# Pairwise field products: the next tile's x is loaded from ScalarE's queue at the fifth unit of a tile

**Profile.** The page is one execution under the profiler, slowest core; times in us unless marked ns, Lnnn a source line. Parts: engine busy times, 40 slices in busy tenths (PEclk is TensorE's granted clock), DMA queues, the critical chain, the costliest instruction groups (busy, mean ns, idle before and its releaser), DMA issues.

```text
span 1580.2 us, 23528 instructions
## 1 busy us (share of the span) xinstructions
PE 1297.5 (82%) x5984; PEld 971.6 (61%) x5984; DVE 1246.3 (79%) x1278; ACT 683.1 (43%) x1664; POOL 153.8 (10%) x71
## 2 busy tenths in 40 slices
PE   6678888888888888888888888888888888888887
PEld 4466666666666666666666666666666666666665
DVE  8978878777887778787778787778787778877787
ACT  6644443444433444433444433444434444333443
POOL 1001101011100011010111010111010111010110
PEclk9879999999999999999999999999999999999999
DMA  8879999999999999999999999999999999999998
GB/s 284 288 275 351 369 373 357 352 364 350 372 378 352 352 366 350 380 371 352 361 355 359 381 361 351 366 350 370 376 356 352 366 350 371 376 355 352 365 369 350
DMA packets 147472, 562.01 MB, mean 356 GB/s; under 512 B 16385, under 2 KB 16513, under 8 KB 143489
## 3 DMA queue, kind: packets, MB, share of 16 engines
q1 hardware_dynamic: 147456, 561.84, 91.9%
HBM read 41.68 MB, written 520.09 MB: 356 GB/s over the span
## 4 chain that ended last, share of the span: by engine, by line
PE 50%; DVE 17%; DMA 14%; issue 9%; ACT 8%; SPq 0%; ACTq 0%; DVEq 0%
PE products L361 45%; DVE stage L409 15%; DMA out<-stage 14%; ACT x_turned L291 8%; PE turned L342 5%; DVE w L387 2%; DMA x_rows<-x 0%; ACTq L287 0%; SPq L215 0%; ACT w L301 0%; SPq L199 0%; DVEq L402 0%; DVEq L405 0%; DVEq L179 0%; ACT x_parts L269 0%
## 5 line engine op out<-in xcount | busy, mean ns | idle before, releaser
L409 DVE TENSOR_TENSOR stage<-products,x_rows 128x896 f32<-128x896 f32 (+13 forms) x1216 | 1200.6, 1024 | 322.7 <-PE products L361 229.7
L361 PE MATMUL products<-w,x_turned 128*128 128x512 f32 (+7 forms) x4992 | 1222.6, 385 | 241.4 <-DVE stage L409 145.7
L361 PEld LDWEIGHTS products<-w,x_turned 128*128 128x128 f32 x4992 | 848.0, 198 | 526.7 <-DVE stage L409 344.9
L291 ACT ACTIVATE x_turned<-turned 64x256 fp32r<-64x256 f32 (+3 forms) x1536 | 575.1, 374 | 884.5 <-PE turned L342 836.5
L251 POOL TENSOR_TENSOR x_parts<-x_rows,x_parts 128x1024 f32<-128x1024 f32 (+1 forms) x65 | 153.1, 2355 | 1379.4 <-ACT x_parts L269 1379.4
L342 PE MATMUL turned<-identity,x_parts 128*128 128x128 f32 x992 | 196.8, 281 | 36.8 <-ACT x_turned L291 32.9
L342 PEld LDWEIGHTS turned<-identity,x_parts 128*128 128x128 f32 x992 | 133.0, 144 | 77.3 <-ACT x_turned L291 40.8
L269 ACT ACTIVATE x_parts<-x_rows 128x1024 fp32r<-128x1024 f32 (+1 forms) x65 | 68.0, 1047 | 2.4 <-DMA x_rows<-x 0.8
L387 DVE TENSOR_TENSOR w<-w_raw,w 64x512 fp32r<-64x512 f32 x62 | 45.7, 738 | 8.1 <-ACT w L301 6.8
L301 ACT ACTIVATE w<-w_raw 64x512 fp32r<-64x512 f32 x62 | 38.9, 628 | 3.1 <-DMA w_raw<-wt 1.8
L269 ACT ACT_TABLE_LOAD x1 | 1.3, 1283 | 0.7 <-PEq L428 0.7
## 6 DMA issues: line engine op xcount, KB each, us to landing
out<-stage SPq DMA_DIRECT2D x192, 480.0 KB, 6.9
out<-stage SPq DMA_DIRECT2D x160, 448.0 KB, 4.3
out<-stage SPq DMA_DIRECT2D x160, 416.0 KB, 3.2
out<-stage SPq DMA_DIRECT2D x64, 736.0 KB, 3.5
out<-stage SPq DMA_DIRECT2D x64, 672.0 KB, 3.5
out<-stage SPq DMA_DIRECT2D x64, 608.0 KB, 4.0
out<-stage SPq DMA_DIRECT2D x64, 512.0 KB, 3.5
x_rows<-x SPq DMA_DIRECT2D x31, 1024.0 KB, 6.8
```

Of the source, the lines that this page charges most:

```text
L291: nc.scalar.activation(x_turned[rows, g % XT_SLOTS, swapped, 0:n, :], turned[g % TURN_SLOTS][source, 0:n, :], COPY) \
L361: last = nc.tensor.matmul(slot[:, c:c + n], weights, w[:, wc:wc + n], start=(swapped == 0), stop=(swapped == 1))
L409: done = nc.vector.tensor_tensor(stage[:, u % STAGES, col:col + n], products[u % PSUM_SLOTS][:, col:col + n], x_rows[:, buffer, j * EMBED: ...
```

**Old kernel.**

| what | before |
|---|---|
| time, median of 3 | 1580.03 us |
| span of the profiled execution (the times of the three runs) | 1580.2 us (1580.17, 1579.92, 1580.03) |
| TensorE matmul busy | 1297.5 us, 82% |
| VectorE busy | 1246.3 us, 79% |
| ScalarE busy | 683.1 us, 43% |
| GpSimd busy | 153.8 us, 10% |
| DMA packets' time, share of 16 engines | 91.9% |
| bytes moved | 562.01 MB, mean 356 GB/s |
| chain that ended last | PE 50%, DVE 17%, DMA out<-stage 14%, issue 9%, ACT 8% |
| from issue to landing, median | x_rows 6.8 us; stores of 480 KB 6.9 us, of 416 KB 3.2 us |

**Reference program.**

```python
# feature_emb: (4096, 32, 64) f32,  W: (496, 64, 64) f32
PAIRS = list(combinations(range(32), 2))        # 496 pairs (i, j), i < j
v_i = feature_emb[:, idx_i, :]
v_j = feature_emb[:, idx_j, :]
proj = einsum('bpe,pfe->bpf', v_i, W)           # per pair: v_i @ W[p].T
return proj * v_j                               # (4096, 496, 64) f32
```

**Patch.** SyncE no longer issues the load of the next tile's x. ScalarE does, on its own queue, at the fifth unit (u = 4) of a tile, after it has waited, in all tiles but the first, until the tile before is finished.

```diff
+LOAD_X_AT = 4
...
         @block.sync
         def _(sp):
-            def load_x(t, buffer):
-                sp.dma_start(x_rows[:, buffer, :], x[bass.ds(t * P, P), :]).then_inc(x_landed[buffer], 16)
-
...
                     sp.dma_start(out[bass.ds(t * P, P), start:start + cols], stage[:, u % STAGES, 0:cols]) \
                         .then_inc(stored[u % STAGES], 16)
-                    if u == 0 and not last:
-
-                        load_x(t + 1, 1 - buffer)
...
         @block.scalar
         def _(act):
+            def load_x(t, buffer, first):
+
+                if not first:
+                    act.wait_ge(unit_done, (t - 1) * N)
+                act.dma_start(x_rows[:, buffer, :], x[bass.ds(t * P, P), :]).then_inc(x_landed[buffer], 16)
+
...
                     if first:
                         for k in chunks_asked_at(u):
                             round_w(k)
+                    if u == LOAD_X_AT and not last:
+                        load_x(t + 1, 1 - buffer, first)
                     if u == SPLIT_UPPER_AT:
                         split_high_half(t, buffer, 1, first)
```

**Outcome.** Slower: a run takes 1.0% more time than it did.

The kernel takes 1596.08 us (median of four runs, 1594.43 to 1597.59), before 1580.10 us; ratio 1.0101, 95% interval 1.0087 to 1.0115. It is 16 us slower, where 1534 us were forecast. The profiled execution took 1597.59 us, its span is 1595.8 us.

The account below looks back on a forecast made before the run. The prediction took output stores, through the five stage buffers, to bound the kernel where the change acts. Of about 3 us a tile, 1.5 us would come back, 31 x 1.5 = 46 us, giving 1534 us, range 1485 to 1579.

Parts of the forecast that it names:

- VectorE's one wait a tile: At unit 6 VectorE waits 2.66 us for unit 1's store, queued behind x; about 3 us a tile can come back.
- the 95 us reckoned as the most: Over 31 tiles, about 3 us a tile given back if the whole pause for the store behind x goes.
- The issue from ScalarE is free: ScalarE sits idle after its group 1 copies, so asking for x there, about 2 us later, costs nothing.
- While x is read the engines are 99% busy: During x's read of some 4.5 us, DMA engines show 99% busy at 205 to 307 GB/s; stores reach 420.
- The sum: Over 31 tiles, 1.5 us a tile comes back: 46 us, so 1534 us.
- the engines share their time: While x is read, stores are slowed for twice as long; some 0.7 us a tile comes back, 22 us.
- stores fill the gaps of the slow read: x costs about 2.5 us instead of 4.5; 2.5 to 3 us a tile come back, 78 to 95 us.
- something between: Between engines sharing time and stores filling x's gaps: 1.5 us a tile comes back, 46 us over 31 tiles.
- a delay of the request: x is asked for about 2 us later in each tile, once ScalarE is through with group 1.
- The strongest way to the other side: Two queues' packets slow each other, several stores land late, VectorE waits 0.6 us more a tile: 1599 us; any slowdown 0.14.
- The slower matmuls behind the wait: After the pause 12 matmuls take 4.25 us, elsewhere 2.98; VectorE's pace hides most, leaving 0.4 us a tile.

**Why the prediction was wrong.**

The main cause of the outcome: on its new queue the load of x is asked for 0.78 us ahead of the next store, and the 16 DMA engines then serve x alone, as they did when it stood on the stores' queue. In a stretch of 2 us in the middle of x they moved 58 packets of x and none of a store, at 238 GB/s (before: 59, none, 242 GB/s). The store behind x took 7.63 us on average (7.24 before), and VectorE waited for its buffer once in each tile, 87.7 us in all and 80.2 before. So nothing was gained. That 16 us were lost goes with a slower read of x itself (478 ns for a row of 8 KB in the median and 418 before); why it is slower stays open.

Where the 16 us sit, from the traces (the kernel with the old queue: x still issued by SyncE, one unit later than before; means over 28 tiles, the fourth to the 31st; "other steps" is the time from the end of unit 0 to the end of unit 13 less the wait):

| us | before | changed | old queue, one unit later | new queue, with the store of unit 0 | new queue, with the store of unit 2 |
|---|---|---|---|---|---|
| median time | 1580.1 | 1596.1 | 1582.9 | 1531.3 | 1550.1 |
| x asked for after the end of unit 0 | 0.73 | 1.83 | 2.03 | 0.18 | 2.58 |
| the next store asked for after x | same queue | 0.78 | same queue | 0.00 | 0.03 |
| wait for a store, a tile | 2.61 | 2.89 | 2.55 | 1.72 | 1.95 |
| other steps of units 1 to 13, a tile | 16.12 | 16.41 | 16.28 | 15.37 | 15.72 |
| time at the lower clock, a tile | 3.41 | 4.02 | 3.53 | 0.24 | 1.46 |
| units 14 to 29 and unit 0, a tile | 29.09 | 29.06 | 29.09 | 29.07 | 29.09 |

All differences lie in units 1 to 13. Changed less before is 0.28 us of wait and 0.29 us of other steps a tile; 0.57 x 30 = 17 us against 16 measured. In the last column 0.03 us is the mean of two kinds of tiles in turn, x 13 ns behind the store (waits of 1.69 us, no time at the lower clock) and x 80 ns ahead of it (2.21 us, 2.9 us at the lower clock).

Point by point:

- *VectorE's one wait a tile, for the store behind x, is the bottleneck there, and about 3 us a tile can be had.* Right in kind: with x in four quarters at four units the kernel took 1512.8 us, 67 us less than before. Of the 95 us reckoned as the most (31 x 3 is 93), some 70% were there; the waits for stores shrank to 59.5 us and no further.
- *The issue from ScalarE is free, and x is asked for about 2 us later, when ScalarE has finished its copies.* Free it was. But it went out while ScalarE was copying, 1.83 us after the end of unit 0 and 0.73 before, so 1.1 us later and not 2.
- *While x is read the engines are 99% busy.* The digit 9 of the profile, from which this was read, says 90% or more; in 2 us of that stretch it was 95%. The sum doesn't need it.
- *Either the engines share their time or stores fill the gaps of the slow read; something between, 1.5 us a tile, comes back.* This is the step that failed. Both cases took for granted that two queues are served side by side. Here x, asked for 0.78 us ahead of the store, had the engines to itself (58 packets of x and none of a store in 2 us), and instead of 1.5 us a tile coming back 0.57 us was lost. Whole loads of 1 MB shared the engines with a store only when both were asked for nearly together. The gap-filling is real, but it needs that: with x asked for in the same moment as the store of unit 0, 55 packets of x and 62 of the store went through in 2 us at 352 GB/s, and the kernel took 1531 us; with x held back to the store of unit 2, 0.75 us later than in the change, it took 1550 us. The trace of the kernel before couldn't show this, as it had one queue only. The prediction had a delay of the request in it, but didn't compare it with the moments at which SyncE asks for its stores.
- *The strongest way to the other side: 0.6 us more wait a tile, 1599 us.* The time was nearly met, by another road: the stores weren't slowed over several units; one store stood behind the whole of x, and half of the loss is the lower clock and what else goes slower behind the wait.
- *The slower matmuls behind the wait cost 0.4 us a tile.* Probably too small. With waits too short to bring the clock down (1531 us, lower clock in 0.24 us a tile) the other steps shrink from 16.12 to 15.37 us, 0.75 us a tile or 23 of the 49 us gained; how much of that is the clock alone no run separates. The Trainium skill says in TensorE: Matmul & The Clock Gate, HAM oscillation, of a matmul kernel that waits for a DMA in each round of its loop, that the matmuls of the next round start cold. This trace agrees: 0.69 of the clock in the 4.6 us behind the wait, 1.00 in the kernel of 1531 us.

Two rules of the Trainium skill bear on it. In DMA: Bandwidth & Descriptors, Issuing engines are not separate DMA queues, the Trainium skill says that DMAs issued from several engines run on the same 16 DMA engines and interleave, and that issuing on several saves only issue time. The changed kernel bears the second part out (1454 us of engine time with two queues, 1452 with one); the kernel of 1531 us doesn't, as x's packets took 106 us of the engines there and 128 in the changed kernel. In DMA: Bandwidth & Descriptors, Queues, rings and completion order, the Trainium skill says that a DMA engine takes its queues in turn, a whole packet of several descriptors from one before it goes to the next. The changed kernel fits that (58 rows of x and none of a store in 2 us). The kernel of 1531 us doesn't: there 48 rows of the store went first in every tile, three for each of the 16 engines, and then about one row of each in turn, 55 of x and 62 of the store in 2 us.

How much is place and how much is queue: with x on the old queue but one unit later the kernel took 1582.9 us, so the place costs 3 us and the queue at that place 13. In that pair the wait is 0.34 us longer a tile, and x lands 7.41 and not 6.67 us after it is asked for. Why the same read is slower there isn't settled. With x moved ahead of the store of unit 0 on the old queue the kernel took 1594.3 us and a row of x 493 ns in the median, so the second queue isn't needed for a loss or a slow read of that size.

How near together must the requests be? In the kernel with x held back to the store of unit 2, x 13 ns behind the store did best, x 80 ns ahead was in between (waits of 1.69 and 2.21 us a tile), and in the one tile with x 0.38 us ahead VectorE waited 2.98 us, as in the changed kernel. What lies between 0.08 and 0.38 us stays open, and so does how far behind a store x may be asked for.

Sharing by itself isn't enough either. With x at the change's place but in four DMAs of 2 KB rows, asked for one behind the other (the last 1.8 us behind the first), 217 rows of x and 92 of stores went through in 2 us at 352 GB/s, and yet the kernel took 1580.4 us, with 74.9 us of waits for stores.

**What to carry to other kernels.**

A second queue didn't by itself let stores pass a large load: what counted was which request went out first, so compare in the trace the moments at which the two engines ask, tile by tile and not as a mean alone. A load that outruns the buffers behind the stores is best cut up and spread (four quarters at four units: 1512.8 us, against 1580.4 us for the same four asked for one behind the other); next best was to ask for it in the same moment as a store, on the other queue (1531 us). And count a long wait with what goes slower behind it, the clock included: here about 0.75 us on 2.6.

**What the runs showed of the hardware.**

- The 8 KB packets of x (reads of HBM) take 307 ns at the least, but 418 ns in the median of the kernel before and 478 ns in the changed one, where they run alone; mixed with the stores' packets of about 4 KB, 327 ns (with the store of unit 0) and 313 ns (with that of unit 2). Summed over all packets of x these are 122, 128, 105 and 107 us of the 16 engines. So a read that shares the engines with stores costs them less than one that has them alone. With the stores counted in, all packets take 1432 us of the engines in the kernel with x beside the store of unit 0, and 1454 us in the changed kernel.
- Behind one wait of VectorE of about 3 us, in which TensorE stood idle for 2.6 us, TensorE's clock falls to its lower level (0.69 over the 4.6 us behind it); two waits of 0.6 and 1.1 us in the same tile left it at 1.00.
